# A new wait layer under an unchanged two-layer transformer kernel

**Profile.** The page is one execution under the profiler, slowest core; times in us unless marked ns, Lnnn a source line. Parts: engine busy times, 40 slices in busy tenths (PEclk is TensorE's granted clock), DMA queues, the critical chain, the costliest instruction groups (busy, mean ns, idle before and its releaser), DMA issues.

```text
span 10165.6 us, 82742 instructions; the slowest of 8 cores (10142.5 to 10165.6 us)
## 1 busy us (share of the span) xinstructions
PE 4598.5 (45%) x19760; PEld 1751.2 (17%) x19760; DVE 2908.2 (29%) x7381; ACT 2569.4 (25%) x5273; POOL 71.1 (1%) x111
## 2 busy tenths in 40 slices
PE   1106753455434554686756768122332333333234
PEld 0002421111111111222212222002211111111111
DVE  4472122222222222111122011331333333333432
ACT  1102323444334432343323433120111111111110
POOL 0000000000000000000000000000000000000000
PEclk9657765555655556555575555555555555555556
DMA  1100101000110001101111010313100000000003
GB/s 44 19 0 9 42 23 31 21 21 25 33 32 23 21 21 25 30 5 34 21 25 30 9 34 7 107 44 54 21 2 3 3 2 3 2 3 2 3 15 132
DMA packets 98370, 249.15 MB, mean 25 GB/s; under 512 B 10996, under 2 KB 52965, under 8 KB 95473
## 3 DMA queue, kind: packets, MB, share of 16 engines
q1 hardware_dynamic: 48674, 168.31, 4.9%
q0 software_dynamic: 49232, 75.55, 4.7%
HBM read 241.98 MB, written 63.96 MB: 30 GB/s over the span
## 4 chain that ended last, share of the span: by engine, by line
PE 39%; DVE 22%; DMA 16%; ACT 11%; issue 11%; DVEq 1%; ACTq 0%; SPq 0%; POOLq 0%
DMA hb<-hb 5%; PE pb L1624 4%; PE pb L1626 4%; DMA hf<-xres 3%; DVE hf L1894 3%; DVE hb L1890 2%; PE pb L1279 2%; PE pb L1651 2%; PE pb L1281 2%; PE pb L1970 2%; ACT hb L2000 2%; DMA xres<-hf 2%; PE pb L1995 2%; PE pb L1134 1%; PE pb L1305 1%
## 5 line engine op out<-in xcount | busy, mean ns | idle before, releaser
L2000 ACT ACTIVATE hb<-pb 128x512 bf16<-128x512 f32 x640 | 348.9, 596 | 1918.0 <-PE pb L1995 1917.3
L1995 PE MATMUL pb<-hb 70*128 70x512 bf16 x640 | 340.3, 590 | 614.7 <-DMA hb<-hb 520.6
L1631 ACT ACTIVATE hb<-pb 128x512 bf16<-128x512 f32 x768 | 458.6, 598 | 445.3 <-PE pb L1626 445.3
L1624 PE MATMUL pb<-hb 64*128 64x512 bf16 x768 | 461.2, 601 | 98.3 <-DVE qx L1616 91.8
L1626 PE MATMUL pb<-qx,ones_row 1*128 1x512 bf16 x768 | 463.8, 604 | 0.0
L1661 DVE COPY hf<-pb 128x1 f32<-128x1 f32 x384 | 60.7, 158 | 1282.4 <-PE pb L1655 1282.4
L1957 PE MATMUL pb<-hb 70*128 70x512 bf16 x64 | 37.4, 584 | 840.0 <-DMA hb<-hb 840.0
L1279 PE MATMUL pb<-hb 64*128 64x512 bf16 x448 | 267.4, 597 | 276.5 <-DVE qx L1268 209.4
L1286 ACT ACTIVATE hb<-pb 128x512 bf16<-128x512 f32 x448 | 260.8, 597 | 179.1 <-PE pb L1281 178.4
L444 PE MATMUL pb<-idf,hf 128*128 128x128 f32 x256 | 85.1, 434 | 482.4 <-DVE hf L436 426.1
L1890 DVE CAST hb<-hf 1x512 bf16<-1x512 f32 x576 | 239.1, 415 | 166.3 <-DMA hb<-hb 110.5
(11 more groups left out here) (451 smaller groups left out, 7347.5 us busy)
## 6 DMA issues: line engine op xcount, KB each, us to landing
hf<-xres SPq DMA_DIRECT2D x136, 512.0 KB
xres<-hf SPq DMA_DIRECT2D x104, 512.0 KB
hf<-x SPq DMA_DIRECT2D x32, 512.0 KB
hb<-wgqT POOLq DMA_DIRECT2D x12, 1024.0 KB, 8.7
hb<-wgoT POOLq DMA_DIRECT2D x12, 1024.0 KB, 8.7
hb<-hb SPq DMA_DIRECT2D x16, 512.0 KB
hb<-wloT POOLq DMA_DIRECT2D x8, 1024.0 KB, 8.0
hb<-wgkvT POOLq DMA_DIRECT2D x8, 1024.0 KB, 9.5
```

The source lines that it names most:

```text
L1624: e.matmul(B[b][:, 0:512], hb[r0:r0 + 64, GK + 1536 * mt + 128 * kt:GK + 1536 * mt + 128 * (kt + 1)], hb[r0:r0 + 64, GQ + 512 * mt:GQ + 51 ...
L1631: S.op("scalar", lambda e, kt=kt, b=b: e.activation(hb[:, PT3 + 512 * kt:PT3 + 512 * (kt + 1)], B[b][:, 0:512], AF.Exp), reads=[PB(b)], wr ...
L1995: S.op("tensor", lambda e, kp=kp, kt=kt, qc=qc, b=b: e.matmul(B[b][:, 0:512], hb[0:70, kp + 128 * kt:kp + 128 * (kt + 1)], hb[0:70, QP4 + ...
L2000: S.op("scalar", lambda e, kt=kt, b=b: e.activation(hb[:, PT4 + 512 * kt:PT4 + 512 * (kt + 1)], B[b][:, 0:512], AF.Exp), reads=[PB(b)], wr ...
```

**Timings so far.**

- time, median of 3 runs: 10188.89 us (10172.92 to 10198.83)
- span of the profiled execution, slowest of 8 cores: 10165.6 us (cores 10142.5 to 10165.6)
- TensorE matmul busy: 4598.5 us (45%)
- VectorE busy: 2908.2 us (29%)
- ScalarE busy: 2569.4 us (25%)
- mean DMA rate: 25 GB/s
- instructions in all; of these counted on the five engine rows: 82742; 52285
- granted TensorE clock, mean of core 1: 0.580

**Task.**

```python
# x: (8, 2048, 1024) f32, one sequence per core
xn = _layernorm(x)
x = x + L0_attn(xn) + L0_ffn(xn)
#   L0_attn: one head of width 1024, causal softmax
#   L0_ffn:  windowed attention (16 heads of 64, window 512, rotary)
#            + routers (20 steps of coordinate descent, top-k)
#            + grouped attention of routed queries and keys (2 groups, 16 heads), scattered back
xn = _layernorm(x)
x = x + L1_attn(xn) + L1_ffn(xn)
#   L1_attn: 16 query heads, 4 key/value heads, position bias, e / (1 + sum e)
#   L1_ffn:  soft mixture of 16 experts with 16 slots each
return x
```

**Modification.** The scheduler is rewritten; the operations that the stages describe, and their order, are the same. Each operation now keeps a vector of what is known to be done once it is done (one entry per engine and per DMA semaphore). A wait is left out where another wait, or an earlier one on the same engine, already implies it. TensorE no longer waits for earlier work of TensorE. On all engines but TensorE the last wait of an operation is attached to its instruction; the others, and all of TensorE's, stay separate wait instructions. Each DMA queue has 16 semaphores in rotation in place of one. Before, each DMA waited until the previous DMA of its queue had landed; now a DMA waits for the one 16 places earlier on its queue.

```diff
+    def _needed(self, o, d):
+        if d.dma:
+            return True
+        if d.eng != o.eng or o.dma:
+            return True
+        return o.eng != "tensor"
...
+        if dma:
+            k = self.qcount[eng]
+            self.qcount[eng] = k + 1
+            o.slot = self.qbase[eng] + k % self.NRING
+            o.val = 16 * (k // self.NRING + 1)
+            prev = self.last_on_slot.get(o.slot)
+            if prev is not None:
+                deps.add(prev)
+            self.last_on_slot[o.slot] = o
+        else:
+            self.count[eng] += 1
+            o.slot = self.eid[eng]
+            o.val = self.count[eng]
+        o.idx = len(self.ops)
+        waits = {}
+        for d in sorted(deps, key=lambda q: -q.idx):
+            if ck[d.slot] >= d.val:
                 continue
-            dep2.add(d)
-        self.deps[o] = dep2
+            waits[d.slot] = d
+            d.need = True
+            ck2 = d.snap
+            self.clock[eng] = ck = [a if a > b else b for a, b in zip(ck, ck2)]
+        ws = list(waits.values())
+        o.waits = [d for d in ws
+                   if not any(q is not d and q.snap[d.slot] >= d.val for q in ws)]
...
-                for waits, o in plan:
-                    for kind, peng, val in waits:
-                        h = dma_sems[peng] if kind == "dma" else sems[peng]
-                        eng.wait_ge(h, val)
-                    ii = inc_idx.get(o)
-                    if ii is not None and ii[0] == "dma" and ii[2] > 16:
-                        eng.wait_ge(dma_sems[ii[1]], ii[2] - 16)
+                for o in plan:
+                    ws = sorted(o.waits, key=lambda d: d.idx)
+                    hs = [(dma_sems[d.slot], d.val) if d.dma else (sems[d.eng], d.rank) for d in ws]
+                    last = None
+                    if o.att and hs:
+                        last = hs.pop()
+                    for h, v in hs:
+                        eng.wait_ge(h, v)
                     instr = o.fn(eng)
...
+                    if last is not None:
+                        instr._wait_ge(last[0], last[1])
+                    if o.dma:
+                        instr.then_inc(dma_sems[o.slot], 16)
+                    elif o.need:
+                        instr.then_inc(sems[o.eng], 1)
```

More of the change, by code:

```diff
@@ L38, with __init__ @@
 class Op:
[L39 to L48, removed]
+    __slots__ = ("eng", "fn", "dma", "tag", "idx", "slot", "val", "need", "waits", "snap", "rank", "att")
+    def __init__(self, eng, fn, dma, tag, att):
+        self.eng, self.fn, self.dma, self.tag, self.att = eng, fn, dma, tag, att
+        self.need = False
+        self.waits = ()
+        self.rank = 0
@@ L51 @@
 class Sched:
     ENGS = ("tensor", "vector", "scalar", "gpsimd", "sync")
+    QUEUES = ("sync", "gpsimd", "scalar")
+    NRING = 16
+    GRAN = 512
     def __init__(self):
         self.ops = []
[L56 to L62, removed]
-        for buf, rect in reads:
[L64 to L67, removed]
-        for buf, rect in writes:
[L69 to L95, removed]
-                continue
-            dep2.add(d)
-        self.deps[o] = dep2
@@ new lines, in __init__, with _cells @@
+        self.bufs = {}
+        self.eid = {e: i for i, e in enumerate(self.ENGS)}
+        self.qbase = {q: 5 + self.NRING * i for i, q in enumerate(self.QUEUES)}
+        nk = 5 + self.NRING * len(self.QUEUES)
+        self.clock = {e: [0] * nk for e in self.ENGS}
+        self.count = {e: 0 for e in self.ENGS}
+        self.qcount = {q: 0 for q in self.QUEUES}
+        self.last_on_slot = {}
+    def _cells(self, buf, rect):
+        d = self.bufs.setdefault(buf, {})
+        for b in range(rect[2] // self.GRAN, (rect[3] - 1) // self.GRAN + 1):
+            c = d.get(b)
+            if c is None:
+                c = d[b] = ({}, {})
+            lo, hi = b * self.GRAN, (b + 1) * self.GRAN
+            yield c, (rect[0], rect[1], max(rect[2], lo), min(rect[3], hi))
@@ new lines, in _needed, with op @@
+    def _needed(self, o, d):
[4 more added lines that the diff above has]
+        return o.eng != "tensor"
+    def op(self, eng, fn, reads=(), writes=(), kind="op", tag="", att=None):
+        dma = kind == "dma"
+        if att is None:
+            att = eng != "tensor"
+        o = Op(eng, fn, dma, tag, att)
+        deps = set()
+        for buf, rect in reads:
+            for (wd, rd), r in self._cells(buf, rect):
+                for wr, wo in wd.items():
+                    if r[1] > wr[0] and wr[1] > r[0] and r[3] > wr[2] and wr[3] > r[2]:
+                        if wo not in deps and self._needed(o, wo):
+                            deps.add(wo)
+        for buf, rect in writes:
+            for (wd, rd), r in self._cells(buf, rect):
+                gone = []
+                for wr, wo in wd.items():
+                    if r[1] > wr[0] and wr[1] > r[0] and r[3] > wr[2] and wr[3] > r[2]:
+                        if wo not in deps and self._needed(o, wo):
+                            deps.add(wo)
+                        if r[0] <= wr[0] and wr[1] <= r[1] and r[2] <= wr[2] and wr[3] <= r[3]:
+                            gone.append(wr)
+                for wr in gone:
+                    del wd[wr]
+                gone = []
+                for key, ro in rd.items():
+                    rr = key[0]
+                    if r[1] > rr[0] and rr[1] > r[0] and r[3] > rr[2] and rr[3] > r[2]:
+                        if ro not in deps and self._needed(o, ro):
+                            deps.add(ro)
+                        if r[0] <= rr[0] and rr[1] <= r[1] and r[2] <= rr[2] and rr[3] <= r[3]:
+                            gone.append(key)
+                for key in gone:
+                    del rd[key]
+        for buf, rect in reads:
+            for (wd, rd), r in self._cells(buf, rect):
+                rd[(r, o if dma else eng)] = o
+        for buf, rect in writes:
+            for (wd, rd), r in self._cells(buf, rect):
+                wd[r] = o
+        deps.discard(o)
+        ck = self.clock[eng]
+        if dma:
[15 more added lines that the diff above has]
+            if ck[d.slot] >= d.val:
+                continue
+            waits[d.slot] = d
[5 more added lines that the diff above has]
+                   if not any(q is not d and q.snap[d.slot] >= d.val for q in ws)]
+        s = list(ck)
+        if s[o.slot] < o.val:
+            s[o.slot] = o.val
+        o.snap = s
@@ L105, in finalize @@
     def finalize(self, blk, sems, dma_sems):
+        rank = {e: 0 for e in self.ENGS}
+        plans = {e: [] for e in self.ENGS}
+        nw = 0
         for o in self.ops:
[L107 to L134, removed]
@@ L135, in finalize @@
-        for e in self.ENGS:
-            plan = plans[e]
-            def section(eng, plan=plan):
-                for waits, o in plan:
-                    for kind, peng, val in waits:
-                        h = dma_sems[peng] if kind == "dma" else sems[peng]
-                        eng.wait_ge(h, val)
-                    ii = inc_idx.get(o)
-                    if ii is not None and ii[0] == "dma" and ii[2] > 16:
-                        eng.wait_ge(dma_sems[ii[1]], ii[2] - 16)
-                    instr = o.fn(eng)
[L147 to L152, removed]
@@ L153, in finalize, with section @@
-        return {"ops": len(self.ops), "incs": sum(o.need_inc for o in self.ops), "waits": nwaits}
+            if not o.dma and o.need:
+                rank[o.eng] += 1
+                o.rank = rank[o.eng]
+            plans[o.eng].append(o)
+            nw += len(o.waits)
+        for e in self.ENGS:
+            def section(eng, plan=plans[e]):
+                for o in plan:
[6 more added lines that the diff above has]
+                        eng.wait_ge(h, v)
+                    instr = o.fn(eng)
+                    if last is not None:
[4 more added lines that the diff above has]
+                        instr.then_inc(sems[o.eng], 1)
+            blk_section(blk, e, section)
@@ L156, in _sel, with blk_section @@
+        return {"ops": len(self.ops), "incs": sum(o.need for o in self.ops), "waits": nw}
+def blk_section(blk, e, section):
+    {"tensor": blk.tensor, "vector": blk.vector, "scalar": blk.scalar,
+     "gpsimd": blk.gpsimd, "sync": blk.sync}[e](section)
 def _sel(e, out, mask, on_true, on_false):
@@ L307, in build_program @@
         sems = {e: es.enter_context(nc.semaphore("se_" + e)) for e in Sched.ENGS}
-        dma_sems = {e: es.enter_context(nc.semaphore("sd_" + e)) for e in ("sync", "gpsimd", "scalar")}
+        dma_sems = {}
+        for qi, q in enumerate(Sched.QUEUES):
+            for k in range(Sched.NRING):
+                dma_sems[5 + Sched.NRING * qi + k] = es.enter_context(nc.semaphore("sd_%s%d" % (q, k)))
         M = {}
```

**After the run.** Change in run time: -9.0%.

The new kernel took 9267.02 us (median of 4 runs, 9226.34 to 9299.12) against 10192.04 us before (median of 4): ratio 0.9099, 95% interval 0.9066 to 0.9131, 925 us less. Its executions lie in two pairs, near 9230 and near 9297 us; in the profiled one, of 9299 us, cores 4 to 7 took 9252 to 9298 us and cores 0 to 3 9187 to 9208 us, and 42 of the 78 us between the medians of the two halves lie in layer 0's attention, where the mean granted TensorE clock was 0.74 to 0.78 on cores 4 to 7 and 0.84 on cores 0 to 3.

What follows compares the result with a forecast made beforehand. The kernel was taken as a long chain of small steps: TensorE 39%, DMA 16%, "issue" 11% (1118 us). 230 + 100 + 300 = 630 us off 10189 us gave 9559 us, predicted as 9560, range 9230 to 9900 us.

Steps and rivals of the forecast that it cites:

- stores that the next load no longer waits for: Residual tile loads no longer wait for the store before them: 270.5 us in 101 waits, of which 230 us taken.
- copies within SBUF that no longer go one by one: Rotated copies within SBUF no longer go one by one: 127.6 us in 60 waits, of which 100 us taken.
- cheaper hand-offs between engines: Riding waits save an instruction on VectorE and ScalarE, and pruning drops their waits for implied work: 300 us.
- somewhat over a quarter: Estimated share of the chain's 1118 us of "issue" that cheaper hand-offs remove: 300 us.
- 0.09 us between dependent VectorE instructions: Step read from the profile before: a dependent VectorE instruction starts 0.09 us after the one before it.
- two DMA terms: With 16 semaphores, loads stop waiting for stores (230 us) and copies within SBUF stop going one by one (100 us).
- a part that was left out: Expert weight loads were said to gain likewise from 16 semaphores, but were left out of the sum.
- Pruning was given a share of the hand-offs: Pruning drops VectorE and ScalarE waits for work already implied; counted with riding waits in the 300 us.
- The grouped attention gave little: In the grouped attention little of the hand-off gain comes, since TensorE runs there without gaps; no size given.
- The way to the other side: Riding waits hold engines as long as separate ones, and transfers in flight together lengthen one another: 10,250 us; slower had 0.04.

**Why the prediction was right, and which of its terms was too small.**

The forecast was 9560 us, 9230 to 9900, faster; the kernel took 9267 us, 37 us inside the low end. The forecast was a sum of three terms: 230 us for stores that the next load no longer waits for, 100 us for copies within SBUF that no longer go one by one, and 300 us for cheaper hand-offs between engines. All three causes are there, but the hand-offs gave about twice their term and the stores and copies less than theirs. That the time still fell into the range is in part its width of 670 us.

**The main cause: the wait that rides on the instruction.** With every wait put back as an instruction of its own, and nothing else changed, the kernel took 9795 us, 0.9644 of the kernel before in place of 0.9099: 555 of the 925 us. With riding waits on VectorE alone it took 9495 us, on ScalarE alone 9582 us, so they give 305 and 215 us by themselves.

**The hand-off term was mis-sized: 300 us forecast, about 600 measured** (555 by riding, 43 to 62 by pruning). The step that was too small is "somewhat over a quarter" of the 1118 us that the chain of work that ended last has as "issue", time in which an engine waits for nothing that the profile shows: half went, from 1078 to 549 us by the finer figures. The wait instructions themselves, which the chain counts apart, went too, 94 us of VectorE's and 35 us of ScalarE's. The lines of the chain from which the term was taken had the gap right, 0.09 us between dependent VectorE instructions, but the prediction never said what would be left of it. The trace of the new kernel has 34 ns where there were 105 (13.0 us over 384 instructions, 40.2 before), and 32 where there were 95 on ScalarE. A wait instruction costs more than itself: its 0.02 us, and a step before and after it. The Trainium skill, in "Advanced Engine Details and Errata", section "Sequencer Loop", says that an engine instruction is queued and waits for its semaphores there, while a control instruction is executed in the sequencer's microcode. It gives no times; the 105 and 34 ns would fit a separate wait being such a control instruction, which no run here shows.

**What the prediction didn't see: a wait instruction also holds the table load that stands behind it.** The kernel's text has no such loads; they are put ahead of an activation when the program is built. ScalarE's table loads, 1283 ns each, stood between the wait and the exponential. With the wait on the exponential they start 1.8 us earlier, and idle time before 64 of them fell from 114.9 to 1.1 us. When 128 operations alone, those with such a load in the windowed attention, got separate waits again, that stage took 2207 to 2214 us on the eight cores in place of 2127 to 2136: 80 us. That is more than the 49 us by which ScalarE's 215 us exceed the 166 us of its gaps in the chain.

**The two DMA terms, 330 us forecast, gave less, and a part that was left out made up for some of it.** With one semaphore per queue put back the kernel took 0.9380 of the time before in place of 0.9099, 286 us; with the 16 semaphores as nearly the only part of the change it took 9859 us, 303 us under the kernel before. Of that some 80 us lie in the loop over the experts (217 to 221 us on the eight cores with one semaphore, 138 to 141 with 16), whose weight loads the sum left out. So the stores and copies gave some 210 to 220 us. In the loop that adds a bias row, a store of 2.65 us left the chain, but 0.32 us of its issue stayed and the load that now runs beside it took 4.20 us in place of 3.27: 1.4 us gained per tile. The prediction counted the waits for the stores nearly in full. The Trainium skill, in "DMA: Bandwidth & Descriptors", section "Why a DMA increments its semaphore by 16 and not by 1", asks for one semaphore per transfer in flight; both queues here, with 1 and with 16, keep to that, and the one-semaphore queue pays for it by having one transfer in flight.

**Pruning was given a share of the hand-offs and has little.** With the implied waits put back the kernel took 9283 us, 0.9141 in place of 0.9099 with intervals that overlap; against cores 0 to 3 of the new kernel's profiled execution it is 62 us. Where waits are separate instructions pruning is worth some 60 us as well (9859 against 9795 us). That it is so little fits the trace before, where 5503 of VectorE's 7381 operations had one wait; how many of the waits left out lay on the chain was not counted.

**The grouped attention gave little, as forecast**: on the same core 2619 us became 2521 us, 4% less, where the windowed attention became 11% shorter. But its TensorE does not run without gaps, as the prediction had it: it was busy for 1775 of 2617 us before. **The way to the other side came in part**, in which transfers in flight together lengthen one another and the chain's short copies grow: the copies within SBUF on the chain took 1.74 us in the median before and after, but the loads of the residual stream went from 3.28 to 4.21 us.

Open: whether TensorE's waits would gain as well. Its step after ScalarE is still 0.14 us; riding waits there weren't tried. Of the 555 us by riding, some 60 us are told by neither the gaps, which were expected to give 418, nor the 80 us of table loads; the 37 table loads outside those 128 may be part of it, at most 48 us by an estimate from 1283 ns each.

**What to carry to other kernels.**

In a kernel that is a chain of short dependent steps, look in the chain at what stands between two dependent instructions: a wait instruction there cost 60 to 70 ns each time here, some 6200 times on the chain of the kernel with all waits separate, and moving the waits onto their instructions gave 5.45%, with the table loads that it freed, where leaving out waits gave 0.4 to 0.6%. Look also at what the build has put between a wait and its instruction; a table load belongs ahead of the wait. When a DMA leaves the chain, count only what the transfers beside it don't take back.

**What the runs showed of the hardware that was not expected.**

- A function-table load of ScalarE (1283 ns) runs ahead of a riding wait and behind a separate one: 1.1 against 114.6 us of idle time before 64 loads.
- A load of one 128x1024 f32 tile took 3.27 us behind a store that had landed and 4.20 to 4.88 us beside a store of the same size.
